# Where the gather queue waits for its landings in a fused graph layer

## The chip, the cores and the metric

The kernel runs on one core of a Trainium2 chip. The metric is the device time of one execution in microseconds, as the median of several runs. The engines are TensorE (PE), VectorE (DVE), ScalarE (ACT), GpSimd (POOL) and SyncE (SP). POOL issues all gathers of this kernel as indirect DMAs.

## The reference, cut to what matters

One layer over 6250 nodes with 256 channels and 200,000 edges, which the kernel sorts by the row that they are summed into. Its input is normalised, and two branches are added to the residual: a graph attention over the edges and a quadratic attention over all nodes. A mixture of eight experts follows.

```
xn = layernorm(x)
Wh = (xn @ W).reshape(N, 4, 64)
e  = leaky_relu(Wh[src]·a_src + Wh[dst]·a_dst);  e = exp(e - max(e))
alpha = e / segment_sum(e, src)[src]
h  = segment_sum(Wh[dst] * alpha, src) + Wh;  gnn = relu(layernorm(h) @ ffn_w + ffn_b)
y  = A (q q)(k k v) + scale^2 q (k v) + scale^4 sum(v)     # per head, k and q normalised
mix = (y[1:] / y[0]) @ Wproj.T + bproj
x = x + gnn + mix;  x = x + experts(layernorm(x))
```

## The kernel before, in words

The first stage normalises the rows, makes the projections, stores them to DRAM and sorts the edges on DVE. Each node's row of the table in DRAM has 260 numbers (256 channels and 4 scores).

The middle stage is what the change touches. The edges are cut into 391 groups of 512 (NGR), and a group is gathered by four indirect DMAs of 128 rows each into one of four buffers G. The work on the edges runs in 440 steps (STEPS), four to a lap: since a step belongs to one tile of 128 rows, a group at a tile's border takes more than one step. Beside these steps the quadratic attention is worked off: in laps 0 to 51 (LAPS_K = 52) its key sums, in laps 52 to 100 (49 tiles, NT) the attention outputs, and in laps 101 to 109 nothing.

For a step, DVE waits until enough groups are reported as landed (`dve.wait_ge(landed, need)`, L1553), makes the scores (L1557 to L1561), ACT makes exponentials (L1109), DVE weighs the gathered rows (L1567, semaphore `gw_done`), PE sums them by row (L2048) and DVE adds the sum to `agg` (L1575). Between these, DVE makes the features of the attention (L1584 to L1587), PE transposes and multiplies them (L2082 to L2114).

POOL's queue has, for each group in order: the load of a number from a table (L877), the copy of the next group's indices (L872), the wait that the buffer is free, that is, until the weighing of the group four back is done (L881), the wait for its own index copy (L882), and four gathers (L886). A gather raises the semaphore of its buffer by 16 when it has landed. POOL itself passes this on: `report` (L892) waits until the four gathers of a group have landed and raises `landed` by one. It has to stand somewhere in POOL's queue, and what is behind it waits too. For a group in an odd slot the report stands ahead of the first gather of the next, even one. For a group in an even slot it stands in the middle of the next, odd one, behind its third gather.

The loop over groups goes over laps of four groups, from lap 1 to 96, with the first lap and the last three groups written out. The end of the middle stage needs all groups: DVE reduces the maxima (L1698) when the last step has been added.

Of the kernel before, what the change touches and what calls it, by code (L numbers as in the profile page):

```python
# [28 lines left out]
NT = -(-N // P)  # L29
# [32 lines left out]
NGR = -(-E // GE)  # L62
STEPS = -(-(NGR + NT - 1) // 4) * 4
# [82 lines left out]
def _build(nc, t, ctx):  # L146
# [325 lines left out]
    LAPS_K = PAIRS * KL  # L472
# [10 lines left out]
    for name, skew in SKEW.items():  # L483
        for b, begins in BEGIN.items():
            todo = [(BOFF[b] + at + skew[part], part < 6, g, part) for g, at in zip(range(*BATCHES[b + 1]), begins) for part in skew]
            for n, _, g, part in sorted(todo):
                due_parts[name][n].append((g, part))
            if name in ("dve", "sp"):
                due_parts[name][BOFF[b] + begins[-1] + 11].append((b + 1, "list"))
            if name == "dve":  # L490
                due_parts[name][BOFF[b] + begins[-1] + 12].append((b + 1, "places"))
# [28 lines left out]
    def alone(engine, s, value):  # L520

        engine.wait_ge(s, value)
        engine.sem_inc(idle, 1)
# [226 lines left out]
    def _(pool):  # L750
# [118 lines left out]
        def take_index(k):  # L869
            if k.after(4):  # L870
                alone(pool, gathered[k.slot], 16 * U * k.lap)
            pool.tensor_copy(ixbuf[:, k.slot, :].bitcast(I32), col_step[:, bass.ds(k.n, 1), :].rearrange("p a u -> p (a u)")).then_inc(idx_ready, 1)  # L872

        def gather(k):

            if k.after(4):
                free = pool.value_load(first_step[0:1, bass.ds(k.n - 3, 1)], min_val=1, max_val=STEPS)  # L877
            if (k + 1).inside(NGR):
                take_index(k + 1)
            if k.after(4):  # L880
                pool.wait_ge(gw_done, free)  # L881
            alone(pool, idx_ready, k.n + 1)  # L882
            if k.slot % 2 == 0 and k.after(1):
                report(k + -1)
            for u in range(U):
                pool.indirect_dma_start(G[:, k.slot, u, :], None, table,  # L886
                                        bass.IndirectOffsetOnAxis(ap=ixbuf[:, k.slot, u:u + 1].bitcast(I32), axis=0)
                                        ).then_inc(gathered[k.slot], 16)
                if u == 2 and k.slot % 2 == 1:
                    report(k + -1)  # L890

        def report(k):  # L892

            pool.wait_ge(gathered[k.slot], 16 * U * (k.lap + 1))
            pool.sem_inc(landed, 1)  # L895

        take_index(At(0, 0, 4))
        for s in range(4):
            gather(At(0, s, 4))
        with pool.Fori(1, NGR // 4) as i:  # L900
            for s in range(4):
                gather(At(i, s, 4))
        for s in range(NGR % 4):
            gather(At(NGR // 4, s, 4))
        report(At(NGR // 4, NGR % 4 - 1, 4))
# [1391 lines left out]
```

## Time and profile before

| | |
|---|---|
| median of 3 runs | 3826.91 us (3823.96 to 3831.09) |
| profiled execution | 3819.4 us, its span 3817.6 us |
| granted TensorE clock, mean | 0.88 |
| POOL | 2174.3 us busy, 57% of the span |
| DVE | 2745.3 us busy, 72% |
| PE | 2897.7 us busy, 76% |
| gathers | 1564, a median of 0.946 us of POOL's time each between 1700 and 2821 us |

An engine is busy while one of its instructions runs. Idle time before an instruction is put down to what released it; where that is a DMA, the engine waited for a landing, and "issue" is time in which nothing that the profile shows was waited for. POOLq is POOL's own queue: the semaphore that it raises at L895. The share of an engine in the whole span says little here, because stages with different limits are averaged.

### The profile page before, as it was taken

The page shows a single profiled execution, that of the slowest core. Times are in us where ns is not written, and L with a number is a line of the kernel's source. Part 1 is how long each engine was busy: PE and PEld are TensorE (multiplying, and loading weights), DVE is VectorE, ACT ScalarE, POOL GpSimd, SP SyncE. Part 2 cuts the span into 40 slices and gives each one's busy share as a digit, 9 for nine tenths or more (in the row PEclk, how much of TensorE's full clock was granted, in tenths as well). Part 3 has the DMA queues.
Part 4 walks back from the last instruction along what each step waited for, and adds up shares of the span by engine and source line. Part 5 has one row for each costly group of instructions (what it writes and reads, how often), then busy time and mean ns, then how long its engine had stood idle before and what let it go on. Part 6 is the DMA issues. An engine that isn't in the chain of part 4 may idle for free. (4 is left out here: it accounts for less than half of the span.)

```text
span 3817.6 us, 80191 instructions
## 1 busy us (share of the span) xinstructions
PE 2897.7 (76%) x17657; PEld 2061.2 (54%) x17657; DVE 2745.3 (72%) x6376; ACT 1937.9 (51%) x5742; POOL 2174.3 (57%) x2438
## 2 busy tenths in 40 slices
PE   3888637767766767668899889999886546887995
PEld 1443324444444434446777767777764335776994
DVE  8999987777777778777787878887775474545222
ACT  4877613333333334335666656665653315565773
POOL 5878746666666666656666666666666612324142
PEclk8888868888888888889999999999996778999997
DMA  2222234444444444444444444444444343445354
GB/s 60 103 93 95 82 99 122 123 130 121 123 131 121 124 129 120 122 127 117 120 120 117 119 118 119 118 120 121 117 116 104 96 157 118 128 129 166 100 177 121
DMA packets 326431, 452.92 MB, mean 119 GB/s; under 512 B 79020, under 2 KB 261482, under 8 KB 326052
## 3 DMA queue, kind: packets, MB, share of 16 engines
q0 software_dynamic: 85552, 236.37, 22.5%
q1 hardware_dynamic: 217896, 194.32, 17.7%
q10 hardware_dynamic: 22860, 20.83, 1.9%
q8 instruction: 48, 0.79, 0.1%
q14 instruction: 75, 0.61, 0.1%
HBM read 366.49 MB, written 84.82 MB: 118 GB/s over the span
## 5 line engine op out<-in xcount | busy, mean ns | idle before, releaser
L886 POOL DMA_INDIRECT room<-table,room x1564 | 1514.6, 968 | 930.0 <-DMA room<-table,room 513.0
L2048 PE MATMUL bank<-room 128*128 128x260 f32 x3520 | 1007.6, 436 | 425.2 <-DVE room L1567 315.1
L2048 PEld LDWEIGHTS bank<-room 128*128 128x128 f32 x3520 | 724.5, 217 | 563.7 <-issue 448.5
L1567 DVE TENSOR_TENSOR room<-room,bank 128x1024 f32<-128x1024 f32 x440 | 533.5, 1213 | 10.7 <-ACT bank L1109 8.4
L1109 ACT ACTIVATE bank<-room 128x16 f32<-128x16 f32 x440 | 81.8, 186 | 779.4 <-DVE room L1561 763.4
L1584 DVE TENSOR_TENSOR room<-bank,room 128x1024 f32<-128x1024 f32 x392 | 477.2, 1217 | 0.0
L1557 DVE TENSOR_REDUCE room<-bank 128x32 f32<-128x128 f32 x440 | 126.0, 286 | 364.5 <-POOLq L895 333.6
L1102 ACT ACTIVATE spare<-away,ones 128x512 bf16<-128x512 bf16 x440 | 317.6, 722 | 55.9 <-ACT away L1099 9.7
L1099 ACT ACTIVATE away<-spare,minus_p 128x512 bf16<-128x512 bf16 x440 | 313.8, 713 | 0.8 <-DMA spare<-rows_dram 0.6
L1886 DVE TENSOR_TENSOR planes<-bank,spare 128x256 f32<-128x256 f32 x119 | 50.6, 425 | 345.3 <-PE bank L2244 301.3
L2082 PE MATMUL bank<-ident,room 128*128 128x128 f32 x1764 | 253.4, 293 | 31.9 <-DVE room L1587 31.1
L1177 ACT ACTIVATE room<-bank 128x512 f32<-128x512 f32 (+1 forms) x588 | 243.9, 483 | 18.3 <-ACT room L1164 12.5
L1976 PE MATMUL bank<-room 128*128 128x264 f32 (+1 forms) x588 | 243.7, 553 | 7.2 <-ACT room L1010 6.9
L2057 PE MATMUL bank<-room 128*33 128x512 f32 (+1 forms) x1568 | 247.9, 437 | 0.0
L2082 PEld LDWEIGHTS bank<-ident,room 128*128 128x128 f32 x1764 | 204.8, 149 | 78.4 <-issue 78.2
L2232 PE MATMUL bank<-room 128*128 128x128 f32 x1904 | 237.4, 279 | 0.0
L1117 ACT ACTIVATE bank<-room 128x96 f32<-128x96 f32 x392 | 97.6, 249 | 273.4 <-DVE room L1587 268.8
L2244 PE MATMUL bank<-room 128*128 x952 | 226.9, 380 | 6.7 <-DVE planes L1886 5.2
L2232 PEld LDWEIGHTS bank<-room 128*128 128x128 f32 x1904 | 227.9, 196 | 0.1
L2093 PE MATMUL bank<-room,kvm 128*33 128x128 f32 x3136 | 221.7, 286 | 0.0
L1575 DVE TENSOR_TENSOR agg<-agg,bank 128x260 f32 x440 | 187.1, 425 | 38.0 <-issue 21.5
L958 POOL DMA_INDIRECT col_step<-y_dram,room x98 | 97.2, 992 | 201.8 <-issue 168.5
(321 smaller groups left out, 4921.9 us busy)
## 6 DMA issues: line engine op xcount, KB each, us to landing
spare<-rows_dram SPq DMA_DIRECT2D x440, 128.0 KB
room<-table,room POOLq DMA_INDIRECT x1564
kv_dram<-room SPq DMA_DIRECT2D x49, 324.0 KB, 2.2
room<-kv_dram SPq DMA_DIRECT2D x196, 81.0 KB
y_dram<-planes SPq DMA_DIRECT2D x119, 128.0 KB, 1.7
room<-xs_dram ACTq DMA_DIRECT2D x110, 128.0 KB, 2.2
q_dram<-room SPq DMA_DIRECT2D x49, 192.0 KB, 1.9
room<-q_dram SPq DMA_DIRECT2D x196, 48.0 KB
```

Source lines behind the costliest of these rows:

```text
L886: pool.indirect_dma_start(G[:, k.slot, u, :], None, table, bass.IndirectOffsetOnAxis(ap=ixbuf[:, k.slot, u:u + 1].bitcast(I32), axis=0)).t ...
L1099: o.mark(act.activation(away[:, s % 2, :], rows_b[:, s, :], ACT.Abs, bias=minus_p[:, 0:1]))
L1102: act.activation(OHT[:, s, :, :].rearrange("p u n -> p (u n)"), away[:, s % 2, :], ACT.Relu, scale=-1.0, bias=ones[:, 0:1]).then_inc(oht_d ...
L1177: act.activation(featT[:, s % 2, lo:lo + w, :].rearrange("p c n -> p (c n)"), pbank[3 + j][:, 0:w * P], ACT.Copy).then_inc(ft_copied, 1)
L1567: dve.tensor_tensor(Gw[:, h, :, 0:C].rearrange("p u (h d) -> p u h d", h=GH), G[:, bass.ds(slot, 1), :, 0:C].rearrange("p a u (h d) -> p ( ...
L1584: dve.tensor_tensor(f.rearrange("p h (d i) -> p h d i", i=MD), over(y, [[XD, 2], [0, h], [1, MD]]), over(x, [[XD, 2], [1, h], [1, MD]]), A ...
L1976: ins = pe.matmul(out, xnT[:, s, c, :], w[:, c, :], start=(c == 0), stop=(c == 1 and bias is None))
L2048: ins = pe.matmul(pbank[1 + h][:, 0:TW], OH[:, s, u, :], Gw[:, h, u, :], start=(u == 0), stop=(u == U - 1))
L2057: ins = pe.matmul(pbank[bnk][HEAD2 * hh:HEAD2 * hh + V1, 0:MAIN if bnk == 5 else HEAD2], v1, f, start=False, stop=False, skip_group_check= ...
L2082: ins = pe.transpose(pbank[3 + j][:, x * P:(x + 1) * P], src, ident[:])
L2232: ins = pe.matmul(pbank[4 + n % 2][:, c * P:(c + 1) * P], w1_t[:, n % 2, kc * HID + c * P:kc * HID + (c + 1) * P], xT_t[:, n % 2, kc, :], ...
L2244: ins = pe.matmul(pbank[6 + n % 2][:, 0:C], h_t[:, n % 2, c, :], w2[:, bass.ds(e, 1), c, :].rearrange("p a n -> p (a n)"), start=(c == 0), ...
```

## The change

`gather` gets an argument `each`. With it, the report of the group before stands ahead of the first gather for odd slots as well, and the one behind the third gather is left out. The loop is cut into three: `each` is true for laps 46 to 88 of the groups, about those that are gathered while attention outputs are made, and false ahead of and behind them. Nothing else is touched.

```
-        def gather(k):
+        def gather(k, each=False):
...
-            if k.slot % 2 == 0 and k.after(1):
+            if (each or k.slot % 2 == 0) and k.after(1):
                 report(k + -1)
             for u in range(U):
                 pool.indirect_dma_start(G[:, k.slot, u, :], None, table,
...
-                if u == 2 and k.slot % 2 == 1:
+                if u == 2 and k.slot % 2 == 1 and not each:
                     report(k + -1)
...
-        with pool.Fori(1, NGR // 4) as i:
-            for s in range(4):
-                gather(At(i, s, 4))
+        q_first, q_end = LAPS_K * NGR // STEPS, (LAPS_K + NT) * NGR // STEPS
+        for first, end, each in ((1, q_first, False), (q_first, q_end, True), (q_end, NGR // 4, False)):
+            with pool.Fori(first, end) as i:
+                for s in range(4):
+                    gather(At(i, s, 4), each)
```

## Rows read from the trace of the kernel before

**Rows 1.** Page, busy us (share of the span) and instructions of each engine:
```profile
PE 2897.7 (76%) x17657; PEld 2061.2 (54%) x17657; DVE 2745.3 (72%) x6376; ACT 1937.9 (51%) x5742; POOL 2174.3 (57%) x2438
```

**Rows 2.** Busy time by stretches, cut where the edit begins and ends:
```profile
core 0: us, PE busy (x) PEld busy (x) DVE busy (x) ACT busy (x) POOL busy (x), PEclk, DMA share, GB/s
553.50:1700.00 1146.50, 807.35 (x4194) 485.86 (x4193) 874.87 (x2217) 432.05 (x1212) 720.85 (x900) 0.86 0.47 124
1700.00:2821.00 1121.00, 1000.80 (x8121) 788.71 (x8121) 893.64 (x2268) 677.97 (x1874) 708.19 (x861) 0.95 0.45 119
2821.00:3045.00 224.00, 141.57 (x696) 100.47 (x693) 126.42 (x330) 83.10 (x221) 143.03 (x169) 0.76 0.40 105
```

**Rows 3.** Line 886, 1700 to 2821 us; idle us, times by releaser:
```profile
L886 POOL DMA_INDIRECT room<-table,room x689: 940/946/1443, 1700.1 to 2821.0; - x173
  DMA room<-table,room: 229.5, 97
  issue: 175.8, 577
  DVE room L1567: 8.7, 15
```

**Rows 4.** The same line, 553.5 to 1700 us:
```profile
L886 POOL DMA_INDIRECT room<-table,room x720: 940/946/982, 553.5 to 1696.5; - x180
```

**Rows 5.** DVE's longest wait, 1700 to 2821 us (total us, times, longest):
```profile
DVE room L1557 <- POOLq L895: 96.0, 65, 5.8
```

**Rows 6.** Timeline of POOL (start, us, ..., idle before), groups 246 to 248:
```profile
2104.38 0.97 POOL L886 DMA_INDIRECT room<-table,room  x1 [2.37 <-DMA room<-table,room]
2105.65 0.95 POOL L886 DMA_INDIRECT room<-table,room  x1 [0.30 <-issue]
2106.90 0.95 POOL L886 DMA_INDIRECT room<-table,room  x1 [0.30 <-issue]
2108.15 0.95 POOL L886 DMA_INDIRECT room<-table,room  x1 [0.30 <-issue]
2109.11 0.19 POOL L872 COPY room<-col_step 128x4 int32 x1
2109.46 0.98 POOL L886 DMA_INDIRECT room<-table,room  x1 [0.16 <-issue]
2110.75 0.94 POOL L886 DMA_INDIRECT room<-table,room  x1 [0.30 <-issue]
2111.99 0.94 POOL L886 DMA_INDIRECT room<-table,room  x1 [0.30 <-issue]
2113.24 0.98 POOL L886 DMA_INDIRECT room<-table,room  x1 [0.30 <-issue]
2114.22 0.20 POOL L872 COPY room<-col_step 128x4 int32 x1
2116.80 0.97 POOL L886 DMA_INDIRECT room<-table,room  x1 [2.38 <-DMA room<-table,room]
```

**Rows 7.** Timeline of DVE beside it, the step that group 246 released:
```profile
2111.06 0.29 DVE L1557 TENSOR_REDUCE room<-bank 128x32 f32<-128x128 f32 x1 [2.12 <-POOLq L895]
```

**Rows 8.** Line 886, 2821 to 3045 us; idle us, times:
```profile
L886 POOL DMA_INDIRECT room<-table,room x136: 940/947/1464, 2821.0 to 3041.9; - x136
  DMA room<-table,room: 47.4, 19
```

**Rows 9.** Timeline of POOL: two waits, group 388, and behind the last gather:
```profile
2124.42 0.95 POOL L886 DMA_INDIRECT room<-table,room  x1 [0.30 <-DMA room<-table,room]
...
2130.22 0.97 POOL L886 DMA_INDIRECT room<-table,room  x1 [3.40 <-DMA room<-table,room]
...
3032.63 0.97 POOL L886 DMA_INDIRECT room<-table,room  x1 [2.46 <-DMA room<-table,room]
...
3059.76 0.18 POOL L909 IOTA room<- 1x49 f32 x1 [7.13 <-issue]
```

**Rows 10.** Timeline of DVE at the end of the middle stage:
```profile
3052.44 0.29 DVE L1557 TENSOR_REDUCE room<-bank 128x32 f32<-128x128 f32 x1 [4.14 <-POOLq L895]
...
3061.74 0.18 DVE L1698 TENSOR_REDUCE dmax<-zmax 128x4 f32<-128x16 f32 x1
```

## The prediction, made before the changed kernel was run

> **What bounds the kernel now.** I read the busy page first and let no engine's share decide: the busiest, PE, has 76% of the span and POOL only 57% [rows 1]. The table by stretches comes next. I cut it at the groups of gathers where the edit begins and ends. The loop runs over four groups at a time, and with NGR = 391, STEPS = 440 and LAPS_K = 52 the new bounds are 52·391//440 = 46 and 101·391//440 = 89. So laps 46 to 88, groups 184 to 355, are the changed ones: 172 groups, 86 of them odd. In the trace 720 gathers (180 groups) stand between 553.5 and 1696.5 us behind the first 16, and group 184 starts at 1700.1, group 356 at 2821.0 [rows 3, 4]. The changed stretch is thus 1120.9 us long, or 13.03 us for a pair of groups. In it PE is busy 1000.8 us, DVE 893.6, POOL 708.2 [rows 2].
>
> The view that decides is POOL's own idle time by releaser. In the 1121 us it is busy 708.2 us and idle before gathers 229.5 us for a landing, 175.8 us for nothing (the 0.30 us between two gathers) and 8.7 us for DVE [rows 3]. That adds up to 1122 us: no time of POOL is left that something else would own, and the engine that frees its buffers, DVE, holds it up for 8.7 us in all. The other way round, DVE waits 96.0 us in 65 waits for POOL to report a landing [rows 5]. So POOL's cycle of issuing and waiting sets the pace, and DVE follows a little ahead of its own limit.
>
> One pair of groups shows the cycle [rows 6]. Group 246 (even) waits 2.37 us for the landing of 245, then issues four gathers at 1.25 us each; 0.16 us after the index copy the odd group 247 follows without a wait; it ends at 2114.22, and 248 waits 2.38 us again. From 2104.38 to 2116.80 that is 12.42 us. The report of the even landing stands behind the third odd gather and costs POOL nothing there: DVE was released at 2111.06 [rows 7], 1.95 us after the even group's last gather ended at 2109.11 and while the second odd gather was running.
>
> **The change part by part.** *Removed:* the wait behind the third gather of 86 odd groups. It costs nothing in the pair shown, since the fourth gather follows at the usual 0.30 us; even where it stalls now and then, it goes with the new wait standing ahead of it. I count 0.
>
> *Added:* the same wait ahead of the first gather of these 86 groups. It is the instruction that even groups have already, in the same place, so the trace prices it. Behind it on POOL are all four gathers of the odd group and the next group's index copy; DVE's score step waits for those gathers. In the stretch POOL waited 97 times for a landing, 229.5 us in total [rows 3]. The even groups 184 to 356 account for 87 of them; the other ten I take to be ordinary 0.30 us gaps with that label, as the one at 2124.42 [rows 9], so an even group waits (229.5 − 10·0.30)/87 = 2.60 us. The gap that it replaces at an odd group is 0.16 us. 86·(2.60 − 0.16) = 86·2.44 = 210 us.
>
> Nothing hides it. A wait on POOL would be covered only where POOL waits for DVE anyway, and that is 8.7 us. Nor does a landing get much shorter: an even landing has the odd gathers behind it now and will have none, as an odd landing has none when it is waited for; that is why the even groups' waits are the right price.
>
> Ends of the price. From below: the common short wait, 2.37 us [rows 6], gives 86·2.21 = 190 us. From above: the last stretch has 19 such waits with 47.4 us [rows 8]; less two short ones over 17 even groups that is 2.75, so 86·2.59 = 223 us; and a single wait where other loads are in the way took 3.40 us [rows 9], which at every odd group would be 279 us. I take 2.44, because it comes from the same stretch with the same loads beside it.
>
> A rule speaks against the change by itself. The Trainium skill's page "DMA: Bandwidth & Descriptors" (section "Anatomy of one DMA — SWDGE (gpsimd) path") says that a transfer issued by POOL pays about 2.0 us that do not depend on its size, most of it the wait until the write is confirmed, plus its bytes at 436 GB/s. For 128 rows of 1,040 bytes this makes an estimate of 2.31 us, and 86·2.31 = 198 us in place of 210.
>
> *Moved:* the report of 86 even landings to DVE goes ahead of three gathers. As it left with the landing already (1.95 us), DVE gains nothing. *Three loops in place of one:* two more entries and exits. The exit in the trace is between groups 387 and 388, and 388 waits 2.46 us, like any even group; the code behind the last gather cost 7.13 us of issue [rows 9]. I count 0, with 2·7.1 = 14 us as the dear end.
>
> *What is late next.* The pair's period becomes 13.03 + 2.44 = 15.47 us. DVE's own need stays (1121 − 96.0 us), ACT's and PE's work fits, so DVE's waits for POOL grow by nearly the whole sum. The stretches ahead of and behind this one keep their cycle, and the end is tied to POOL too: after the last landing DVE is released at 3052.44 having waited 4.14 us, and 9.30 us later it reduces the maxima that open the last part [rows 10]. So all of it reaches the end.
>
> *Sum.* Span 3817.6 + 210 = 4027.6 us; the run around it took 3819.4, so 4029 by the profiled run. That run lies 7.5 us under the median of 3826.9, and so I say 4037 us against the median: 5.5% slower. (A measurement of this kernel can tell about 0.2%, 8 us, from no change.)
>
> **The rivals.**
> *DVE sets the pace, and the wait falls into slack (not slower).* There are four gather buffers; if POOL ran ahead of DVE until these were full, a later start of odd groups would take the place of a wait for a free buffer. It decides from the point at which POOL waits for DVE for more than the added 2.44 us per pair. The time would be 3827. For it: DVE idles for POOL only 96.0 us of 1121, so the two are close. Against it: closeness helps only below POOL's pace, and POOL's waits for DVE are 15 with 8.7 us in all, 0.1 us per pair. 3%.
>
> *PE takes over (slower still).* With 19% more time per pair PE's share falls from 1000.8 of 1121 us to 75%, and its granted clock with it: it was 0.95 here, 0.86 in the stretch ahead (807.4 of 1146.5 us busy), 0.76 in the one behind (141.6 of 224) [rows 2]. At 0.80, PE's work would be 1000.8·0.95/0.80 = 1188 us, within the new 1331. PE becomes the bound only below 0.95·1000.8/1331 = 0.71; at 0.60 the stretch would take 1585 us, 464 more than now, and the whole 4290. Against it: a PE that bounds is busy, and the clock was highest where it was busiest. 3%.
>
> *Half the waits are hollow (the change does less than it says).* Should the even landing be over by the time POOL's sequencer comes to it at every second odd group, 43·2.44 = 105 us remain: 3932. For it: the sequencer may lag behind the gathers that it has handed out. Against it: the same lag exists at even groups, and there the short wait of 2.37 us is whole. 4%.
>
> **How the numbers follow.** The forecast has 90%. Its own spread: 190 us (4017) to 253 us (4080), the latter from 86·2.78, a mean wait between 2.75 and 3.40, with the loops' 14 us; a few us off the lower end for the median's own scatter give 4010 to 4080. That holds some 8 in 10 with the rivals outside, so it is the range. Slower by over 0.2%: the forecast, PE's rival, the hollow waits, less a rest that the rows don't exclude: 95%. Of the 3% for slack and this rest, 3% go to within 0.2% and 2% to faster.
>
> **What would show it.** In the changed profile group 356 starts near 3031 instead of 2821.0, and group 184 still near 1700. POOL's idle time for landings in that stretch rises from 229.5 to about 440 us with some 173 long waits; every odd group starts 2.4 to 3.4 us after the index copy of the one before. DVE's waits for the report rise from 96.0 to about 300 us, PE's granted clock falls below 0.95, and the stretch behind keeps its 224 us. The prediction is wrong if POOL's waits for DVE take the place of landings, if odd landings come much sooner than even ones did, or if the stretches outside move by more than a few us.

## The result and the profile after

The changed kernel takes 4129.2 us (median of 8 runs, 4121.5 to 4136.3) against 3827.8 us for the kernel before on the same chips: a ratio of 1.078, interval [1.0768, 1.0798]. It is slower, as forecast, but by 301 us where I had said 210, and that lies above the range of 4010 to 4080 us.

The profiled execution has a span of 4129.9 us, 312 more than before. The table by stretches, cut at groups 4, 184 and 356 as in [rows 2], shows where:

```profile
core 0: us, PE busy (x) PEld busy (x) DVE busy (x) ACT busy (x) POOL busy (x), PEclk, DMA share, GB/s
553.00:1702.10 1149.10, 815.34 (x4195) 486.85 (x4194) 874.95 (x2215) 432.03 (x1212) 720.91 (x901) 0.86 0.47 124
1702.10:3129.10 1427.00, 1118.97 (x8149) 866.66 (x8147) 896.68 (x2271) 675.78 (x1875) 722.25 (x861) 0.88 0.36 94
3129.10:3357.00 227.90, 144.76 (x663) 101.73 (x664) 125.46 (x326) 82.16 (x219) 143.92 (x169) 0.72 0.40 103
```

The changed stretch grew from 1121 to 1427 us, by 306; the other two kept their time to within 4 us. Line 886 in this stretch (gathers; then idle us and times by releaser) answers to [rows 3]:

```profile
L886 POOL DMA_INDIRECT room<-table,room x689: 940/947/1432, 1702.1 to 3129.1; - x173
  DMA room<-table,room: 537.2, 173
  issue: 144.6, 435
  DVE room L1569: 24.7, 81
```

There are the 173 waits that I expected, but 537.2 us in them where I expected about 440: 3.11 us each in place of 2.60. The DVE share is no wait for a buffer: its 81 idle times are the usual 0.30 us between two gathers under another name, and "issue" lost as much. DVE, on its side, waits for POOL (total us, times, longest), to be held against the 96.0 us of [rows 5]:

```profile
DVE room L1559 <- POOLq L895: 364.1, 124, 5.9
```

So the engine and the mechanism are those of the prediction; the size of one wait is not. The timelines of POOL and SyncE (start, us, ..., idle before) show what stands beside the waits. POOL first:

```profile
2203.80 0.95 POOL L886 DMA_INDIRECT room<-table,room  x1 [0.30 <-issue]
2204.76 0.19 POOL L872 COPY room<-col_step 128x4 int32 x1
2208.06 0.97 POOL L886 DMA_INDIRECT room<-table,room  x1 [3.11 <-DMA room<-table,room]
...
2212.05 0.94 POOL L886 DMA_INDIRECT room<-table,room  x1 [0.30 <-issue]
2212.99 0.20 POOL L872 COPY room<-col_step 128x4 int32 x1
2215.97 0.97 POOL L886 DMA_INDIRECT room<-table,room  x1 [2.79 <-DMA room<-table,room]
```

SyncE in the same time; L566 loads a step's row numbers into all partitions (128 KB), L592 the q rows (48 KB); once a lap it also stores a tile of mixed rows (L596, 128 KB):

```profile
2204.67 0.33 SPq L566 DMA_DIRECT2D spare<-rows_dram  x1
2205.26 0.33 SPq L592 DMA_DIRECT2D room<-q_dram  x1
2211.11 0.34 SPq L566 DMA_DIRECT2D spare<-rows_dram  x1
2211.75 0.33 SPq L592 DMA_DIRECT2D room<-q_dram  x1
```

Both times the row load goes out in the last 2 us before the group's last gather ends (at 2204.75 and 2212.99), so that it moves while POOL waits for that gather to land. The DMA packets in the trace show this: the bytes of the two loads issued at 2211.11 and 2211.75 move from 2212.10 to 2214.50 us, and the last packet of the gathers ends at 2214.82, 1.83 us after POOL was done with the last gather (2.23 us in the round ahead). In the kernel before the loads don't keep step with the groups; SyncE beside groups 246 to 249 [rows 6], whose last gathers end at 2109.11, 2114.22, 2121.53 and 2126.62:

```profile
2103.11 0.34 SPq L566 DMA_DIRECT2D spare<-rows_dram  x1
...
2109.76 0.33 SPq L566 DMA_DIRECT2D spare<-rows_dram  x1
...
2114.85 0.33 SPq L566 DMA_DIRECT2D spare<-rows_dram  x1
...
2121.43 0.33 SPq L566 DMA_DIRECT2D spare<-rows_dram  x1
...
2125.99 0.34 SPq L566 DMA_DIRECT2D spare<-rows_dram  x1
```

Of these, only the last falls just ahead of a landing that POOL waits for, that of group 249: it is the wait of 3.40 us in [rows 9].

I counted, from the issue times in the traces, the groups from 184 to 355 in which a row load is issued within the 2 us before the last gather's end: 51 of 172 before (14 of the 86 odd ones, the only ones that were waited for), 148 of 172 after. The reason can be followed in one round in the timelines of DVE and ACT in the kernel after:

```profile
2207.33 0.29 DVE L1559 TENSOR_REDUCE room<-bank 128x32 f32<-128x128 f32 x1 [2.23 <-POOLq L895]
```

```profile
2208.72 0.19 ACT L1111 ACTIVATE bank<-room 128x16 f32<-128x16 f32 x1 [3.29 <-DVE room L1563]
...
2210.18 0.73 ACT L1101 ACTIVATE away<-spare,minus_p 128x512 bf16<-128x512 bf16 x1
```

A landing releases DVE, its scores release ACT, ACT has taken the rows by 2210.91, and SyncE loads the next ones at 2211.11. With POOL waiting at each group, the next group's gathers start from that same landing (2208.06), and both chains reach about the same time in most rounds (148 of 172). Before, steps and pairs of groups drifted against each other.

### The profile page after: what moved, and what is told of

Same layout as the page of the kernel before. It is cut to its first block and busy times, and to the rows that moved or that the text cites. A ratio compares the mean times of both kernels' runs of the same rounds, so it can differ in the third digit from the quotient of the medians.

```text
span 4129.9 us, 80193 instructions
## 1 busy us (share of the span) xinstructions
PE 3035.1 (73%) x17657; PEld 2141.3 (52%) x17657; DVE 2748.1 (67%) x6376; ACT 1936.3 (47%) x5742; POOL 2189.6 (53%) x2438
## 5 line engine op out<-in xcount | busy, mean ns | idle before, releaser
L886 POOL DMA_INDIRECT room<-table,room x1564 | 1532.9, 980 | 1227.7 <-DMA room<-table,room 823.8
L2050 PE MATMUL bank<-room 128*128 128x260 f32 x3520 | 1041.7, 447 | 420.9 <-DVE room L1569 313.5
L2050 PEld LDWEIGHTS bank<-room 128*128 128x128 f32 x3520 | 749.2, 224 | 569.1 <-issue 444.1
L2084 PE MATMUL bank<-ident,room 128*128 128x128 f32 x1764 | 294.6, 324 | 56.9 <-DVE room L1589 56.8
L2084 PEld LDWEIGHTS bank<-ident,room 128*128 128x128 f32 x1764 | 240.2, 167 | 109.8 <-issue 108.6
L2095 PE MATMUL bank<-room,kvm 128*33 128x128 f32 x3136 | 244.8, 306 | 0.0
L2234 PEld LDWEIGHTS bank<-room 128*128 128x128 f32 x1904 | 226.6, 195 | 0.1
L2092 PE MATMUL bank<-room 128*97 128x128 f32 x392 | 95.1, 327 | 165.1 <-ACT room L1179 164.6
```

The source lines that it names most:

```text
L886: pool.indirect_dma_start(G[:, k.slot, u, :], None, table, bass.IndirectOffsetOnAxis(ap=ixbuf[:, k.slot, u:u + 1].bitcast(I32), axis=0)).t ...
L2050: ins = pe.matmul(pbank[1 + h][:, 0:TW], OH[:, s, u, :], Gw[:, h, u, :], start=(u == 0), stop=(u == U - 1))
L2084: ins = pe.transpose(pbank[3 + j][:, x * P:(x + 1) * P], src, ident[:])
L2095: ins = pe.matmul(out[HEAD2 * hh:HEAD2 * hh + V1, :], kvm[:, 2 * s + hh, c, :], featT[:, s % 2, hh * FCH + c, :], start=False, stop=(c == ...
L2234: ins = pe.matmul(pbank[4 + n % 2][:, c * P:(c + 1) * P], w1_t[:, n % 2, kc * HID + c * P:kc * HID + (c + 1) * P], xT_t[:, n % 2, kc, :], ...
```

## The experiments

Four theories were to be told apart. **A:** the waits got longer because the loads of SyncE now fall on the last gather of nearly every group. **B:** a group that starts from an idle queue lands later by itself. **C:** the time is elsewhere in POOL's idle time. **D:** it is the volume of traffic, whenever it comes. All times are medians, with the ratio to the kernel before run beside them. In the edits, "..." marks lines left out.

**The loads made small, in the kernel after and in the one before.**

```
-        def load_row(k):
+        def load_row(k, cols=GE):
...
-            sp.dma_start(rows_b[:, k.slot, :], rows_dram[bass.ds(k.n, 1), :] ...
+            sp.dma_start(rows_b[:, k.slot, 0:cols], rows_dram[bass.ds(k.n, 1), 0:cols] ...
...
-            sp.dma_start(unit_in[:, s, 0:2 * XD], q_dram[bass.ds(q * P, P), ...
+            sp.dma_start(unit_in[0:16, s, 0:2 * XD], q_dram[bass.ds(q * P, 16), ...
...
-                load_row(At(q + (LAPS_K + 1), s, 4))
+                load_row(At(q + (LAPS_K + 1), s, 4), 64)      # columns of 512
```

These two kernels leave the rest of each tile unloaded and serve for the time alone.

> The changed kernel with less data in the two loads that SyncE issues once a step in the attention-output stage: the row numbers load 64 of 512 columns (16 KB in place of 128) and the q rows 16 of 128 partitions (6 KB in place of 48); when they are issued and waited for stays the same, the rest of each tile is stale. Theory A (the landings that POOL waits for got longer, 3.11 us of idle time each in place of the 2.60 forecast, because these loads now fall on the last gather of nearly every group): without their data a wait falls to 2.4 to 2.5 us, so 172 waits give back about 115 us: 4015 us, between 4000 and 4035. Rival B (a group that starts behind a landing starts from an idle queue and is slower by itself): waits stay at 3.1 us, 4129 us. Rival C (the added time is not in landings but in POOL's other idle time): unchanged as well, 4129 us.

Measured: 4055.8 us, ratio 1.061 [1.0592, 1.0627], so 73 us less than the kernel after. Line 886 in its stretch of 1358 us:

```profile
L886 POOL DMA_INDIRECT room<-table,room x689: 942/947/1396, 1700.6 to 3058.9; - x173
  DMA room<-table,room: 470.7, 173
```

A wait falls from 3.11 to 2.72 us. B and C by themselves are out: they expected 4129. But I had expected 2.4 to 2.5 and 4015 us. The loads still go out at the same time (140 of 172 groups by the count above), the row load still goes to 128 partitions, and the 128 KB store was left as it was. In the trace 37 waits have that store issued between 2 us before and 1 us after the last gather's end, and they are 0.27 us longer than the others, 10 us in all; what holds the rest wasn't tried.

> The kernel before with the same smaller loads as the run beside it. Theory A: only the 87 waits ahead of even groups are exposed and the loads fall on them only by chance (2.60 us on average, 2.37 when undisturbed), so about 87 times 0.2 = 17 us go: 3808 us, between 3800 and 3818. The added wait alone, as the difference of the two small kernels, then costs 86 times about 2.3 = 200 us. Rival B: 3828 us, and the difference between the two small kernels stays about 300 us.

Measured: 3816.2 us, ratio 0.9977 [0.9968, 0.9987]: 8 us less, where 17 were expected. In the kernel before the loads cost next to nothing, since they fall on a waited-for landing only now and then. The difference between the two small kernels is 240 us, not the 200 that I expected and not the 300 of rival B.

**The loads at full size, at another time.** The row load waits for the scores of the step four back, which come right behind a landing:

```
-        def load_row(k):
+        def load_row(k, free=rows_taken):
...
-                sp.wait_ge(rows_taken, k.n - 3)
+                sp.wait_ge(free, k.n - 3)
...
-                load_row(At(q + (LAPS_K + 1), s, 4))
-                load_q(q, s)
-                if s == 1:
+                if s == 0:
                     store_mix(q - 3)
+                load_q(q, s)
+                load_row(At(q + (LAPS_K + 1), s, 4), z_done)   # was: rows_taken
```

> The changed kernel with the same loads of full size at another time: SyncE issues the row load when the scores four steps ahead of it are made (z_done) in place of when ACT has taken the rows, which puts it right behind a landing, while the first gathers of the next group are issued; the q load goes ahead of the row load, and the store of the mixed rows ahead of both. Theory A with the phase as its cause: the same bytes move, but the last gather of a group is clear of them, and a wait falls from 3.11 to 2.4 to 2.6 us: 4010 to 4045 us. Rival D (it is the volume of traffic beside the gathers, whenever it comes): about 4129 us.

Measured: 4037.0 us, ratio 1.056 [1.0543, 1.0578], 92 us less than the kernel after with the same bytes moved. Line 886 in its stretch of 1338 us:

```profile
L886 POOL DMA_INDIRECT room<-table,room x689: 941/947/1374, 1700.6 to 3038.8; - x173
  DMA room<-table,room: 447.6, 173
```

That is 2.59 us a wait, the price that I had taken (2.60). Timelines of POOL and of SyncE in this kernel:

```profile
2306.24 0.98 POOL L886 DMA_INDIRECT room<-table,room  x1 [2.55 <-DMA room<-table,room]
...
2310.31 0.94 POOL L886 DMA_INDIRECT room<-table,room  x1 [0.30 <-issue]
2311.25 0.20 POOL L872 COPY room<-col_step 128x4 int32 x1
2313.86 0.97 POOL L886 DMA_INDIRECT room<-table,room  x1 [2.41 <-DMA room<-table,room]
```

```profile
2307.04 0.33 SPq L566 DMA_DIRECT2D spare<-rows_dram  x1
2307.64 0.33 SPq L592 DMA_DIRECT2D room<-q_dram  x1
2314.76 0.33 SPq L566 DMA_DIRECT2D spare<-rows_dram  x1
2315.37 0.33 SPq L592 DMA_DIRECT2D room<-q_dram  x1
```

The loads go out 4.2 us before the last gather's end, beside the first gathers, and only 19 of 172 groups have a row load in the last 2 us. Their bytes have moved by 2310.34, before the last gather ends at 2311.25, and the gathers' last packet ends 1.45 us after that. Rival D falls: it is not the volume, it is when it comes.

**Control: only the order of SyncE's queue.** The edit is the one above, with the row load still waiting for `rows_taken`.

> Control for the run with the late loads (4037 us): only the order in SyncE's queue as there (store of the mixed rows, q load, row load), but the row load still waits for the rows to be taken and not for the scores. Theory A (what gave back 92 us is the phase of the loads, which the wait for the scores sets): the loads still go out in the last gather of a group, 4129 us, between 4110 and 4140. Rival E (the order did it): about 4037 us.

Measured: 4113.3 us, ratio 1.0751 [1.0733, 1.0769]. Of the 92 us the order gives 16, the wait that sets the phase 76. Its line 886 has 517.2 us in 173 waits (2.99 each), and the load falls into the last 2 us in 142 of 172 groups:

```profile
  DMA room<-table,room: 517.2, 173
```

**Half of the change.** Of the added waits those ahead of slot 1 stay; for slot 3 the report is behind the third gather again:

```
-            if (each or k.slot % 2 == 0) and k.after(1):
+            if (each and k.slot == 1 or k.slot % 2 == 0) and k.after(1):
...
-                if u == 2 and k.slot % 2 == 1 and not each:
+                if u == 2 and k.slot % 2 == 1 and not (each and k.slot == 1):
```

> The changed kernel with half of its edit: in the 43 laps the report stands ahead of the gathers of slot 1, while in slot 3 it stays behind the third gather as before; so 43 waits are added, not 86. In the changed kernel each added wait came with 3.56 us of the pair (1427 less 1121 over 86). Theory A (about 2.5 us belong to a wait itself and 1.0 us to the loads that fall on the last gathers once every group waits): the loads don't keep step with a cycle of four groups that has one without a wait, at least not fully, so 43 times 2.5 to 3.0 = 108 to 129 us: 3932 to 3953 us. Rival F (every added wait costs 3.56 us whatever stands around it): 43 times 3.56 = 153 us, 3977 us.

Measured: 3941.8 us, ratio 1.0297 [1.028, 1.0314]: 114 us for 43 waits, 2.66 each, inside the range of A and well off the 153 us of rival F. The second half of the waits costs 187 us and the first 114. With one group in four not waited for, the load falls into the last 2 us in 75 groups of 172, and a wait takes 2.73 us, counted one by one (the 136 below have some ordinary gaps of 0.30 us among them).

```profile
  DMA room<-table,room: 353.1, 136
```

**The same waits, sorted by the load.** The traces tell A from B a second time, within one kernel. These are POOL's waits for the landings of groups 184 to 355, counted from the start times in the traces and split by whether a row load is issued in the 2 us before the last gather's end:

| kernel | waits, mean us | with a row load | without |
|---|---|---|---|
| before | 86, 2.63 | 14, 3.45 | 72, 2.47 |
| late loads | 172, 2.59 | 19, 3.52 | 153, 2.47 |
| half of the change | 129, 2.73 | 47, 3.20 | 82, 2.46 |
| after | 172, 3.11 | 148, 3.16 | 24, 2.80 |

Without a row load a wait takes the same 2.47 us whether every second group is waited for or each, which leaves nothing for B. In the kernel after, 11 of those 24 have one 2 to 3 us before the end and average 3.01 us; the other 13 average 2.62, or 2.48 without one of 4.29. The longest wait, 6.11 us ahead of group 185, stands beside loads of weights (L619).

**The opposite of the change.** To see whether POOL's cycle is the bound, as the prediction's first part says, the report goes behind the third gather for all groups: first everywhere, then in the 43 laps alone.

```
-            if k.slot % 2 == 0 and k.after(1):
-                report(k + -1)
...
-                if u == 2 and k.slot % 2 == 1:
+                if u == 2 and k.after(1):
```

> The kernel before with the report of every group, odd ones too, behind the third gather of the next group, so that POOL waits ahead of no group. If POOL's cycle of issue and landing waits is the bound of the whole edge stage, as the prediction read it, the cycle falls to two times 5.08 = 10.2 us per pair and DVE takes over at 11.9 us in the attention-output stage (its 1121 us less the 96.0 us it waits for POOL, over 86 pairs), about 10.9 us in the stage ahead: some 100 us less in the one, 165 in the other, 50 behind: 3520 us, between 3480 and 3620. If something else set the pace and POOL's wait only stood in its slack: 3828 us.

Measured: 3504.3 us, ratio 0.9171 [0.9156, 0.9186]. This is the fastest version, 320 us below the kernel before and 625 below the kernel after. The idle time of its line of gathers, whole run (before it was 513.0 us for landings, 228 times), and DVE's wait for the report:

```profile
L884 POOL DMA_INDIRECT room<-table,room x1564: 940/946/2339, 521.0 to 2731.5; - x196
  issue: 411.7, 1409
  DVE room L1565: 168.1, 83
  DMA room<-table,room: 28.8, 60
```

```profile
DVE room L1555 <- POOLq L893: 33.4, 25, 3.3
```

The landing waits are all but gone, and POOL waits for DVE instead, 168.1 us: DVE has become the bound, and it waits 33.4 us for POOL in the whole run (25 times). Its stretches take 974.4 us (1146.5 before) and 1017.3 us (1121.0 before); in the second PE, busy 951.9 us, is close behind:

```profile
545.50:1519.90 974.40, 699.60 (x4195) 425.67 (x4195) 866.26 (x2210) 431.06 (x1208) 721.37 (x901) 0.99 0.55 146
1519.90:2537.20 1017.30, 951.86 (x8066) 752.01 (x8064) 887.73 (x2265) 670.61 (x1865) 706.75 (x861) 0.99 0.50 131
```

In the next run `each` of the changed kernel puts every report behind the third gather in laps 46 to 88, and the other laps stay as before.

> The opposite of the change in the same 43 laps: every report, odd ones too, behind the third gather of the next group, so that POOL waits ahead of no group there; the other laps as before. If POOL's cycle is the bound in this stage alone as the rows of before say: the pair goes from 13.03 to 11.85 us, as in the run with this everywhere, 86 times 1.18 = 101 us less: 3725 us, between 3710 and 3745. If the gain of that run came mostly from elsewhere or needs its whole stage: 3780 to 3825 us.

Measured: 3714.8 us, ratio 0.9703 [0.9687, 0.9719], 113 us less in these laps alone; the stretch takes 1014.5 us, 11.8 a pair, and POOL's idle time there reads

```profile
  issue: 183.8, 614
  DVE room L1569: 101.7, 44
  DMA room<-table,room: 10.7, 18
```

## Why the prediction was right in its kind and wrong in its size

*What bounds the kernel: right.* POOL's cycle of issue and landing waits set the pace before. Taking the waits out gives 8% and makes DVE the bound at 11.8 us a pair, where the prediction's numbers (1121 − 96.0 over 86) say 11.9.

*Nothing hides the added wait: right.* The stretch grew with the waits, POOL's waits for DVE stayed at gaps of 0.30 us, and DVE's wait for POOL rose by 268 us.

*Moved report, removed wait, loops: right at next to nothing.* The stretches ahead of and behind the change moved by 3 and 4 us, and at the seams of the loops POOL waits no longer than elsewhere (2.70 us ahead of group 184, 3.08 ahead of 356). One removed wait was not free: in the trace before, the last gather of group 185 waited 2.57 us for a landing.

*PE's clock: right.* It fell from 0.95 to 0.88 in the stretch, still above its neighbours (0.86 ahead, 0.72 behind), and PE did not become the bound: 1119 of 1427 us busy.

*The price of a wait: wrong, and this is the step that failed.* I wrote that I took 2.44 us (2.60 less 0.16) "because it comes from the same stretch with the same loads beside it". The loads were the same, their phase wasn't. A wait took 3.11 us, and not only the added ones: the waits of the even groups, which the change doesn't touch, were to stay at 2.60 and rose as well, to 3.08 on average over the timeline (3.14 at odd groups). The price of before was a mean over two kinds of wait: counted one by one it is 2.63, from 72 waits of 2.47 and 14 of 3.45 with a row load beside them. The change put a row load beside most of the waits.

The term "86 added waits" of 210 us came out like this: 307.7 us more in landing waits (537.2 − 229.5), about 15 less in other gaps, 14 more in longer gathers (722.25 − 708.19), 306 in all. Less the 0.16 us that each replaced, the added waits cost 2.98 us each, 256 us, and the waits of the even groups, which the sum had at nothing, another 39. Of the 307.7 us, 218 are there with the loads out of the way (447.6 − 229.5), and 90 come with the loads in the wrong place. With their phase moved, the stretch is 217 us longer than before, close to the 210; that it is so close is in part luck, since a row load stands beside 11% of the waits there and stood beside 16% before. The estimate by the Trainium skill's page "DMA: Bandwidth & Descriptors" (section "Anatomy of one DMA — SWDGE (gpsimd) path"), 2.31 us a wait, lies 0.16 us under the 2.47 of a wait without a row load, and its formula has no term for the load beside it.

The range failed with it. Its upper end, 86·2.78 and 14 us for the loops, lay between a mean from another stretch, 2.75 us, where the loads still drifted, and the single wait of 3.40 us [rows 9], and it left the even groups' waits and the gathers as they were. That row was the sign: it showed what a wait costs when a load is in the way, and the question to ask was how often the new cycle would put one there. The chain from the landing to ACT's taking of the rows and SyncE's load was all in the trace before.

*Rivals.* None of the three came. The one that did, a transfer started by the same landing that starts the next gathers, was not on the list.

## What to carry to other kernels

When a wait is added to the engine that sets the pace, its price is not the mean of such waits in the old schedule: ask which transfers are started by the event that is now waited for, and where in the new cycle they land. Here a mean over drifting phases turned into nearly one fixed phase, once two chains started from the same event; the late loads show that the phase can be a good one too. And a wait that only passes a signal on is best put where work that its engine has already issued covers it: behind the third gather POOL's waits for landings came to 28.8 us in the whole run, ahead of the first gather each cost 2.5 us, and 3.2 to 3.5 with a row load beside its landing.

## What the runs showed of the hardware

Gathers got longer beside one kind of DVE instruction. In the changed stretch 111 of 688 gathers took over 1.05 us, and every one of them overlaps DVE's comparison at L1539, which reads two operands in SBUF; before it was 49, all of them beside it as well. Another 96 gathers overlap it and keep their usual time. Timelines of POOL and DVE in the kernel after:

```profile
2217.25 1.35 POOL L886 DMA_INDIRECT room<-table,room  x1 [0.31 <-issue]
```

```profile
2217.09 0.69 DVE L1539 TENSOR_TENSOR room<-iota_f,row_step 128x512 f32<-128x512 f32 x1
```

In the stretch ahead the same comparison has one operand in PSUM, and there the longest of 720 gathers took 0.982 us [rows 4]. The Trainium skill's page "SBUF — State Buffer" (section "Who interferes with whom") says that a DVE instruction with two SBUF inputs contends with a GpSimd instruction that reads SBUF, because its second input comes through a read interface that the two engines share. The traces fit this: a gather, which reads its indices from SBUF, took up to 1.43 us beside that comparison in place of 0.95. The same section of the Trainium skill reports that `tensor_tensor`, the operation of L1539, did not stall a DMA in its probe; here the issue of gathers beside it did take longer. The longer gathers are worth 14 us of the 306, and no run was made to test the cause by itself.

POOL waits 0.4 to 1.0 us longer for a landing when a row load (with the q load behind it) is issued in the 2 us before the last gather's end: 3.16 against 2.80 us in the kernel after, 3.45 against 2.47 before, 3.52 against 2.47 with the late loads. The DMA engines are busy for only 36% of the stretch after and 45% before, so their mean share does not show it. Which of the two loads it is (128 or 48 KB), and where they meet the gather, is not shown.
